# Which quads of an attention gate go through TensorE: nine in place of eight, split three and six between the images

### What does this kernel compute?

```python
x0 = x                                    # (16, 64, 64, 512)
x  = _gn(x)                               # 32 groups of 16 channels, over all 4096 tokens of an image
q  = softmax(x @ ch_wq_w + ch_wq_b, over the tokens)
z  = (sum over tokens of q * (x @ ch_wv_w + ch_wv_b)) @ ch_wz_w + ch_wz_b
channel_weight = sigmoid(layernorm(z) * ln_gamma + ln_beta)       # one number for a channel of an image
y  = channel_weight * x
k  = softmax(mean over tokens of (y @ sp_wq_w + sp_wq_b))
spatial_weight = sigmoid((y @ sp_wv_w + sp_wv_b) @ k)             # one number for a token
out = x0 + spatial_weight * y
```

### What does the change do?

Two strings of `KINDS` differ in each image, and all four orders in `PLANS` are new. In image 0 quad 4 is laid (`cccd`) where it was turned; in image 1 quads 3 and 7 are turned where they were laid (`bccd`, `bcdd`). Tiles by kind, of 64:

| | a (turned) | b | c | d |
|---|---|---|---|---|
| before: image 0, image 1 | 16, 16 | 3, 3 | 9, 6 | 4, 7 |
| after: image 0, image 1 | 12, 24 | 3, 1 | 12, 3 | 5, 4 |

In the orders, `t`, `x`, `b` of `pe` are turn, dots and back; `r`, `h`, `f`, `m`, `e` of `dve` are row dots, sums of turned dots, finish turned, scale, finish direct; `k`, `g`, `n` of `act` are keep, gate of turned, gate and rows of laid; `d`, `m`, `s` of `pool` are direct (two steps a tile), scale, shift; `L` is the first part, `c` and `C` the chains of image 0 and 1.

```diff
--- before.py
+++ after.py
@@ -38,8 +38,8 @@
 
 
 KINDS = (
-    ("ccdd", "aaaa", "bccc", "aaaa", "aaaa", "bbcd", "aaaa", "cccd"),
-    ("aaaa", "bcdd", "aaaa", "bccd", "aaaa", "ccdd", "aaaa", "bcdd"),
+    ("ccdd", "aaaa", "bccc", "aaaa", "cccd", "bbcd", "aaaa", "cccd"),
+    ("aaaa", "bcdd", "aaaa", "aaaa", "aaaa", "ccdd", "aaaa", "aaaa"),
 )
 TURNED = [(i, q) for i in range(IMAGES) for q in range(QUADS) if KINDS[i][q] == "aaaa"]
 LAID = [(i, q) for i in range(IMAGES) for q in range(QUADS) if KINDS[i][q] != "aaaa"]
@@ -74,22 +74,22 @@
 
 PLANS = dict(
     pe=(
-        "8L w 8L c 3L 2c 3L c L 3c L 5c 4L c 2L c t c t c 2L 2c 2t c C c 2t 2C x c x C 2t b 5C x 3C 2b t b C x t b t "
-        "C 2b C t b C t x 2C x t b C t C b t C b x b x 2t b 2t 2b t x b x t b 3t b x 2b x 2t 3b 2t b t x b x t b t 2b "
-        "2x 4b"
+        "11L w 6L c 2L 2c 3L c L 5c 2L 3c 2L c L c t c t c 4L c t c t c t C t c 2C t c t x C x b 8C x 2b t b x C t b "
+        "C t C 2t C 2b x t b x C b t b C b t C b C 2t x C x t b 2t b x 2b x 2t b t 2b t b x t x b 2t b t 2b x t x b "
+        "2t 2b t b x t b x 2t 2b x b x 4b"
     ),
     dve=(
-        "7L w 12L w 4L 2c 2L c 3L 2c 14L c 8L c 4L c 3L c L c L c L c C L C c 2L c L C 6L c C c C 7r h f C 2e r 2f r "
-        "f C r h r f m C r f C f C f 2C m e C r h r m C r f r C f C e r f r f r h r f r 2f r e r h r f r f e m f r 2f "
-        "h r f m 2f 3r f e r h r 2f e 2f e h f m f e 2f e"
+        "10L w 11L w 2L 2c 3L c 2L 2c 8L c 12L c 3L c 3L 2c L c 3L c C 2L C c 4L c 4L C c 2L C c r C 3r h r e C e 3r "
+        "3f r f C h m 2r C 3r C f C 2r f C r C e h 2f C f r 2f C f m C 2r m e C h r f r f e 2f h 2r 3f r f 2r h m f e "
+        "f r e f h 4f e f e h 4f h 4f"
     ),
     act=(
-        "18L c 4L 2c 3L 2w 3L w L c 3L w c 2k C 2c 3k g k 2C k n k 3n 2g n C n k 2n k g 2n k 5n k C n k 2n g 2C n k n "
-        "g k 2n k n g 3n 2k g 2k 3n g 2k g k n k 2n g 2n k n g n 2k 3n k n k 2n g k g k 2n k n g 2n g 3n"
+        "18L c 5L 2c 3L w L c L w L w L w L c L 2k c k c 3k C k g 2C n g k 3n g 2n C k 4n g 2n 2k n k 4n C g n k n k "
+        "g n k n 2C n k 5n k g k n g 2k 3n g n k n k g k n k n k n g n k g n k n k 2n k g n k n g n k n k g 2k g 2k "
+        "2g"
     ),
     pool=(
-        "20L c 20L 2c L C L 3d m 3d m 2s 2d m 2s m C s m 2s C s d m 2d m s 2d m d 2s m d s d s d m d 2s 2m 2s d 2m 2s "
-        "2d m 2s d"
+        "20L c 17L c 5L C c 6d m 2d s d m s d s 3m s C 2s m s 2m C 2s d s d s d 2m d s m s m 3s m s d m 3d s m s"
     ),
 )
```

### What did one profiled run look like?

How to read it: one execution, slowest core, us unless ns; L and a number is a source line. 1 busy time by engine, 2 the same in 40 slices (tenths; PEclk the granted TensorE clock), 3 DMA queues, 4 the chain that set the end, 5 groups by cost and what they waited for, 6 DMA issues and landing times.

```text
span 168.7 us, 2909 instructions; the slowest of 8 cores (166.3 to 168.7 us)
## 1 busy us (share of the span) xinstructions
PE 128.1 (76%) x960; PEld 70.3 (42%) x960; DVE 140.8 (83%) x272; ACT 103.0 (61%) x173; POOL 134.7 (80%) x124
## 2 busy tenths in 40 slices
PE   4296586569779999999999989399988687575700
PEld 1011010015133258488743877049565456262500
DVE  4187889969999998989987997959999998988731
ACT  3545457376258971641565697459699899896300
POOL 4757989838969996084519999859999999999991
PEclk9999999999999999999999999969999999999585
DMA  4999999999999940000000065065029287778696
GB/s 122 261 303 317 330 344 342 332 346 321 312 347 321 319 174 7 0 0 4 0 2 4 0 280 218 0 278 223 2 105 389 99 344 309 307 258 363 264 342 212
DMA packets 7430, 35.84 MB, mean 212 GB/s; under 512 B 886, under 2 KB 1911, under 8 KB 3704
## 3 DMA queue, kind: packets, MB, share of 16 engines
q1 hardware_dynamic: 7416, 35.67, 59.7%
HBM read 18.89 MB, written 16.78 MB: 211 GB/s over the span
## 4 chain that ended last, share of the span: by engine, by line
POOL 23%; PE 19%; DVE 18%; issue 15%; DMA 15%; SPq 4%; ACT 3%; POOLq 1%; DVEq 0%; ACTq 0%
DMA xs<-x 15%; POOL xs L438 7%; POOL xs L427 5%; PE bank L618 4%; POOL prods L416 4%; PE bank L683 4%; POOL prods L420 4%; PE bank L609 3%; PE bank L712 3%; DVE scores L832 3%; SPq L306 2%; PE bank L603 2%; DVE xs L1004 2%; DVE xs L987 2%; DVE scores L867 1%
## 5 line engine op out<-in xcount | busy, mean ns | idle before, releaser
L388 POOL TENSOR_TENSOR prods<-xs,wq_all 128x512 f32<-128x512 f32 x42 | 52.4, 1282 | 8.9 <-DMA xs<-x 4.8
L460 ACT ACTIVATE ring<-xs 128x1024 f32<-128x1024 f32 x32 | 32.4, 1050 | 19.1 <-DMA xs<-x 18.9
L832 DVE TENSOR_REDUCE scores<-prods 128x32 f32<-128x512 f32 (+1 forms) x48 | 39.1, 853 | 2.9 <-POOL prods L388 2.9
L438 POOL TENSOR_TENSOR xs<-xs,prods 128x512 f32<-128x512 f32 x21 | 28.1, 1354 | 0.1
L522 ACT ACTIVATE ring<-bank,wcol,ucol 128x512 f32<-128x512 f32 x32 | 24.1, 769 | 6.2 <-PE bank L755 4.0
L987 DVE SCALAR_TENSOR_TENSOR xs<-bank,gate,xs 128x512 f32<-128x512 f32 x32 | 23.2, 743 | 3.6 <-ACT gate L539 2.0
L427 POOL TENSOR_TENSOR xs<-xs,prods 128x512 f32<-128x512 f32 x15 | 20.9, 1395 | 5.5 <-ACT prods L571 5.5
L786 PE MATMUL bank<-ident,ring 128*128 128x128 f32 x128 | 20.9, 294 | 4.3 <-DVE xs L987 4.3
L603 PE MATMUL bank<-xs,ones 128*32 128x512 f32 x128 | 18.7, 658 | 6.3 <-DMA xs<-x 6.3
L967 DVE CUSTOM_DVE_ANT_0 junk<-xs,bank,wk_all 128x512 bf16<-128x512 f32 x32 | 23.0, 738 | 0.0
L609 PE MATMUL bank<-ring,ones 128*32 128x512 f32 x128 | 17.8, 630 | 6.0 <-ACT ring L460 5.9
(11 more groups left out here) (137 smaller groups left out, 167.1 us busy)
## 6 DMA issues: line engine op xcount, KB each, us to landing
xs<-x SPq DMA_DIRECT2D x15, 1024.0 KB, 20.5
out<-xs SPq DMA_DIRECT2D x14, 1024.0 KB, 4.3
out<-xs SPq DMA_DIRECT2D x8, 256.0 KB, 3.0
xs<-x SPq DMA_DIRECT2D x2, 512.0 KB, 4.9
wv<-ch_wv_w SPq DMA_DIRECT2D x1, 512.0 KB, 33.5
wz<-ch_wz_w SPq DMA_DIRECT2D x1, 512.0 KB, 30.6
wq<-sp_wq_w SPq DMA_DIRECT2D x1, 512.0 KB, 19.3
wv2t<-sp_wv_w_t SPq DMA_DIRECT2D x1, 512.0 KB, 21.3
```

The costliest lines, as they stand in the source:

```text
L388: g.tensor_tensor(prods[:, n % 2 * QUAD + t, :], xs[:, image, q * QUAD + t, :], wq_all[:], ALU.mult).then_inc(multiplied, 1)
L438: g.tensor_tensor(dst, dst, shift_slot(n), ALU.add).then_inc(shifted, 1)
L460: s.activation(ring[:, at:at + 2, :], xs[:, image, q * QUAD + 2 * half:q * QUAD + 2 * half + 2, :], ACT.Square).then_inc(squared, 1)
L832: v.tensor_reduce(scores[:, image, first:first + step, 0:GROUPS], prods[:, at + lo:at + lo + step, :].rearrange("p t (g e) -> p t g e", e= ...
```

### What were the times without the change?

| | before |
|---|---|
| time, median of 3 runs (lowest to highest) | 171.42 us (171.13 to 172.17) |
| the profiled execution, its own time | 170.4 us |
| its span on the slowest core (all cores) | 168.7 us (166.3 to 168.7) |
| PE busy | 128.1 us (76%) |
| VectorE (DVE) busy | 140.8 us (83%) |
| ScalarE (ACT) busy | 103.0 us (61%) |
| GpSimd (POOL) busy | 134.7 us (80%) |
| granted TensorE clock, mean of that core | 0.964 |
| HBM read, written | 18.89 MB, 16.78 MB |

### What did the forecast say?

GpSimd and VectorE together were taken to bound the second part. VectorE's 2.9 us plus about half its 3.56 us wait, less about 1 us of new latency, gave 3.6 us off 171.4: 167.8 us, range 163.8 to 172.5.

### What happened to the run time?

The kernel now needs 3.6% more time.

| | before | after |
|---|---|---|
| time, median (lowest to highest) | 171.38 us (171.13 to 172.17) | 177.68 us (176.53 to 178.72) |
| ratio, 95% interval | | 1.0359 (1.0265 to 1.0453) |
| span of the profiled execution, slowest core | 168.7 us | 177.0 us |
| spans of the eight cores | 166.3 to 168.7 us | 169.3 to 177.0 us |
| DVE, POOL busy, slowest core | 140.8, 134.7 us | 141.8, 126.2 us |

A forecast was written before the change was run, and what follows sets the result against it.

The forecast's parts named there:

- The change acts in the second part alone, from 80 us on: Unstated premise: every summed term is second-part tile work on GpSimd or VectorE; the first part's order gets no term.
- GpSimd sheds 7.9 us: Second part, GpSimd: two shifts (1.38 us each) and two direct tiles (four operations of about 1.28 us) go, 7.9 us.
- VectorE's 3.56 us wait for the last direct tile: Kernel's end: VectorE waits 3.56 us for GpSimd; about half of that was counted as gain.
- VectorE sheds 2.9 us: Second part, VectorE: four row dots and two direct finishes go, four turned finishes come, a net 2.9 us less.
- the two multiplications of kind `b` that go: Second part, VectorE: two multiplications of kind b go as well, named without a size beside the net 2.9 us.
- The end goes by VectorE's load, some 3.6 us earlier: Kernel's end: GpSimd stops being last and VectorE's load sets the end, 3.6 us off 171.4.
- the step that the end of VectorE is the end of the kernel: Kernel's end: VectorE's saving was taken straight off the kernel's time, with no stores term in the 3.6 us.
- The strongest way to the other side: End: image 1's serial turned quads finish last, image 0's held-back stores pile up; about 174 us; slower by over 1% 0.19.
- six turned quads of image 1 as a serial stream that ends last: Image 1, TensorE, ScalarE, TensorE, VectorE: six turned quads pass serially, the last finishing in the last microseconds; part of 174 us.

### Why was the prediction wrong?

The prediction was 167.8 us, 2% faster; the kernel took 177.68 us, 3.6% slower than 171.38.

**The cause of the measured outcome** is two costs that overlap in part. One is the new order of the steps in the first part, where both images are loaded, summed and scored and the chain of image 0 (its serial row of small steps) runs. With that piece of all four orders put back, the nine turned quads kept, the kernel took 173.52 us, a ratio of 1.0047 (1.0013 to 1.0081) in place of 1.0359. Most of it is three steps in GpSimd's own order: with those alone moved it took 174.40 us (1.0102; 1.0043 to 1.0160). The other is the store queue, which takes the quads in their order: with only the stores issued as quads get ready, the ratio was 1.0121 (1.0049 to 1.0193). With both mended it took 170.08 us (0.9915; 0.9873 to 0.9956). Only then is it faster than the kernel before, by under 1%.

Point by point:

- *The change acts in the second part alone, from 80 us on.* This is the step that failed first. The sum of the prediction had terms for the tiles that change kind and none for the new first part of the orders, though the diff shows it: on GpSimd `20L c 20L 2c L C L` became `20L c 17L c 5L C c`. Each engine takes its steps in a fixed order, so a step put ahead of its input stops all behind it. GpSimd waited 3.4 to 9.1 us for `zvar`, a variance in the chain of image 0 (1.2 to 2.1 us before), with five products behind it that VectorE needed; and image 0's shift row, which stood behind a step of image 1, came at 79.2 to 85.8 us in place of 71.5 to 73.6.

  The price falls on single cores. On core 1 of the kernel after the shift row came at 79.2 us and the first quad of image 0 was ready at 100.1 us; with the first part put back the shift row came at 73.7 to 75.7 us and that quad at 99.6 to 101.5. So on a quiet core the wait costs nothing that shows, and the 3 us or so by which this quad comes behind the 96.5 to 98.6 us of before belong to the rest of the new plan, which both kernels share. On core 2 that quad was ready at 107.3 us. The time is that of the slowest core: spans reached 177.0 us, against 172.3 with the first part put back.

- *Why the cores came apart.* In the profiled run of the kernel after, the last VectorE instruction ended at 161.3 to 164.2 us on six cores and at 167.6 and 168.6 us on cores 0 and 2. Two rows of VectorE show where they part, the same 128x4 product `pool_y`, a step of the chain, on cores 1 and 2:

```profile
58.89 0.18 DVE L902 TENSOR_TENSOR pool_y<-pool_c,cols 128x4 f32<-128x4 f32 x1
```

```profile
58.88 2.64 DVE L902 TENSOR_TENSOR pool_y<-pool_c,cols 128x4 f32<-128x4 f32 x1
```

  On core 2 it took 2.64 us in place of 0.18 (2.62 on core 0, at most 0.99 on the other five cores), TensorE waited for it, and the clock fell from 2.4 GHz to half: TensorE's next instruction, and the windows of core 2 (busy PE, PEld, DVE, ACT, POOL; clock; DMA share; GB/s):

```profile
61.57 2.40 PE L618 MATMUL bank<-pool_y,wv 128*128 128x64 f32 x16 [2.21 <-DVE pool_y L902]
```

```profile
55.00:60.00 5.00, 4.37 (x40) 1.25 (x32) 4.90 (x9) 4.00 (x9) 5.00 (x5) 1.00 0.93 302
60.00:65.00 5.00, 3.43 (x23) 3.43 (x23) 4.29 (x7) 2.69 (x4) 1.50 (x2) 0.80 0.31 115
65.00:70.00 5.00, 5.00 (x23) 4.54 (x22) 2.11 (x8) 0.00 (x0) 0.52 (x1) 0.50 0.01 3
```

  TensorE was busy for 3.43 of the 5 us from 60 to 65 us, and the clock was 0.80 in that stretch and 0.50, the level of 1.2 GHz, in the next. The chain behind it ran at that clock, `zvar` came 4.6 us later than on core 1, and the last VectorE instruction 7.1 us later (168.6 against 161.5). The Trainium skill (TensorE: Matmul & The Clock Gate, Part 1) says that the clock has these two levels and goes by how busy TensorE has been; the rows agree. GpSimd's order adds to such a delay, as one core of the run with its three steps moved suggests: there `pool_y` took 2.60 us and the clock was 0.50 from 65 to 70 us too, but the last VectorE instruction ended 2.5 us behind the median of the other seven cores (164.9 and 162.4 us), where it was 4.6 us on core 2 here (168.6 and 164.0).

  Why so small a product takes 2.64 us shows in the products of GpSimd beside it, on core 1 and then on core 2:

```profile
57.74 1.30 POOL L388 TENSOR_TENSOR prods<-xs,wq_all 128x512 f32<-128x512 f32 x1
```

```profile
57.77 1.28 POOL L388 TENSOR_TENSOR prods<-xs,wq_all 128x512 f32<-128x512 f32 x1
...
60.24 1.25 POOL L388 TENSOR_TENSOR prods<-xs,wq_all 128x512 f32<-128x512 f32 x1
```

  On core 1 `pool_y` ended at 59.06 us and this GpSimd product at 59.04; on core 2 it ended at 61.52 and GpSimd's product at 61.50, the last before GpSimd stood still. On all eight cores `pool_y` ended about 0.02 us after the end of a GpSimd product. With the first part's order put back GpSimd stood idle at this point on five cores, and `pool_y` took 0.16 us on each. The Trainium skill (Advanced Engine Details and Errata, GPSIMD Details) says that GpSimd shares a read and a write interface with VectorE and conflicts with its instructions that have two SBUF inputs, which this one has; the rows agree. Why VectorE got its turn after one GpSimd product on core 1 and only after three on core 2 stays open.

- *GpSimd sheds 7.9 us.* Right: its busy time went from 134.7 to 126.2 us, 8.5 less, and VectorE's 3.56 us wait for the last direct tile was gone.

- *VectorE sheds 2.9 us.* Mis-sized, and hidden on the slow core. With the first part and the store order mended its busy time was 135.3 us, 5.5 less than before. Two things make the difference. The direct finishes that stayed became cheaper: nine took 10.3 us, 1.14 each, where eleven had taken 15.3, 1.39 each. And the two multiplications of kind `b` that go were named in the prediction and left out of its sum; those multiplications fell from six, 4.1 us, to four, 2.7 us.

- *The end goes by VectorE's load, some 3.6 us earlier.* Right for the engines and wrong for the time. With the first part put back the last VectorE instruction ended at 160.5 to 163.4 us against 163.6 to 166.1 before (medians 161.9 and 165.6), 3.7 us earlier. That this meets the 3.6 is in part luck: VectorE shed more work than was counted, and its last wait went from 3.56 to 0.60 us, but it stood idle more on the way (busy for 7.56 us from 150 to 160 us on core 2, against 8.49 on core 7 before). And the step that the end of VectorE is the end of the kernel failed: the span ended 7.7 to 9.4 us behind it and not 2.5 to 2.7. The bytes of the stores are the same (16.78 MB); they came too late. Image 0's 20 laid tiles kept its quad 5 until 133.6 us and its quad 7 until 139.8 us on core 1 of the kernel after (124.4 and 136.4 before), and quad 6, ready at 119.8 us, waited in the queue behind quad 5. From 133.6 us on eleven quads, 11.5 MB, were still to go; at the 350 GB/s of the full stretches that is 33 us, so the span could hardly end before 166.5 us, and it ended at 169.3. The Trainium skill (Trainium Architecture — The Big Picture, What this means for kernel authors) gives about 360 GB/s of HBM bandwidth per core; the full stretches, 338 to 373 GB/s, agree.

- *The strongest way to the other side* was named as stores of image 0 held back and pushed together at the end, 174 us. That mechanism is real, and alone, with the first part put back, it left 173.52 us. It was given too little weight, and its price was not worked out from the rate of the stores. The other half of that sentence, six turned quads of image 1 as a serial stream that ends last, came true without its price: on core 1 GpSimd ended at 155.7 us and the last turned tile at 161.5, but before the change the last turned tile had ended at 161.8, and the last tile of all at 166.1.

What stays open: how the first part's cost splits between GpSimd's order and the other three engines' (1.0102 and 1.0047 have intervals that overlap); which of the two costs is the larger, as the ratios with one of them left, 1.0121 and 1.0047, have intervals that overlap too; and what the kernel before would gain from another store order, which was not run.

### What carries over to other kernels?

When a diff renews an in-order plan, read the whole plan, above all where a step of a slow chain stands ahead of independent work. Such a wait can be free on a quiet core and still make the kernel slower, since it leaves no slack for the core whose chain is late, and the slowest core sets the time. When work is moved between tiles, work out when each store becomes ready in the order in which its queue takes it, and what is then left at the full rate; an engine's gain counts only if that sum still ends first. A balance of busy times alone sees neither.

### What did the runs show of the hardware that was not expected?

- A 128x4 VectorE product with both inputs in SBUF took 0.18 us on one core and 2.64 us on another at the same point of the same kernel. On all eight cores it ended about 0.02 us after a 128x512 product of GpSimd ended. On the two cores where it took over 2.6 us TensorE's clock fell to half, and their last VectorE instruction ended 3.4 us or more behind that of the other six.
- The cores' spread shows how fragile an order is: 1.8 to 5.1 us between the quickest and the slowest core before the change, 6.7 and 7.7 us after it, 2.4 to 4.1 us with three steps of GpSimd moved, and 8.5 us (170.5 to 179.0) in the quickest run of the kernel before with the new first part.
- Stores ran at 338 to 373 GB/s on a core in the stretches of 10 us in which the DMA engines were full, and did not slow the engines: with half of them left out VectorE's last instruction came no earlier (161.9 to 164.9 us against 161.3 to 164.2, without the late cores).
